# Graph convolution with routed experts: earlier x2 transposes, split statistics, and beta's row added by DMA

## The edit

Beta's row leaves the matmuls. Its product with W2 is formed once, spread over all partitions. D's product gets a fourth column of ones, so that it also counts the nodes of each row; that count times Dn is `vrow`. ACT makes `vadd` as `vrow` times the spread row, four times 128x256 in each step, ahead of the first expert's SiLU, and a third accumulating DMA adds it to xb. The transposes of x2's first half move ahead of the second aggregation's first half. Half of the next x's statistics moves behind the low half of x2 (xtl). In the tail, one sum is formed before an output instead of after it.

```diff
+            def add_v(g):
+                gp.wait_ge(vadd_dn, 4 * g + 4)
+                gp.wait_ge(xb_b, 16 * g + 16)
+                tt(spare_v[:, :], mone[:, 0:1], mone[:, 0:1], ALU.mult)
+                gp.dma_start(xb[:, :, :], vadd[:, :, :], accum_op=ALU.add).then_inc(xb_dn, 16)
...
                     if not ffn:
                         add_x(g)
+                    add_b2(g)
+                    if not ffn:
                         prep_x(g + 1)
-                    add_b2(g)
+                    add_v(g)
...
+            def bias_rows(act, g):
+                act.wait_ge(vrow_dn, g + 1)
+                if isinstance(g, int) and g == 0:
+                    act.wait_ge(bw_rdy, 1)
+                    af(vbb[:, :], bank[6][:, 0:D], ACT.Copy).then_inc(vb_set, 1)
+                    act.wait_ge(vb_set, 1)
+                else:
+                    act.wait_ge(xb_dn, 16 * g)
+                for t in range(CT):
+                    af(vadd[:, t, :], vbb[:, :], ACT.Copy, scale=vrow[:, t:t + 1]).then_inc(vadd_dn, 1)
...
+                if conv and ffn:
+                    bias_rows(act, g)
                 if ffn:
                     expert(act, f, 0)
...
                 TS(dna[:, :], dn[:, :], ksc[:, 0:1], None, ALU.mult).then_inc(d_step, 1)
+                TT(vrow[:, :], dn[:, :], bank[D_BANK][:, 0:CT * 4].rearrange("p (t w) -> p t w", w=4)[:, :, 3],
+                   ALU.mult).then_inc(vrow_dn, 1)
...
                 if prep and ffn:
-                    prep_x_stats(g + 1)
+                    prep_x_stats(g + 1, (0, 1))
                 if ffn:
                     for j in range(2):
                         dve.wait_ge(xt_hi, 2 * f + j + 1)
                         s = slice(256 * j, 256 * j + 256)
                         STT(xtl[:, :, s], bank[XT_BANK[j]][:, :].rearrange("p (k c) -> p k c", k=KD), XS,
                             xth[:, :, s], ALU.mult, ALU.subtract).then_inc(xt_lo, 1)
+                if prep and ffn:
+                    prep_x_stats(g + 1, (2, 3))
...
                     if not ffn:
                         setup_scale_b()
-                        setup_bias(bwcol, D // P, W2, HS, vbparts, vb_dn)
                         d_vector(g)
...
                 last_weigh_y(0)
+                last_sum_y(1)
                 last_out(0)
-                last_sum_y(1)
...
-                mm(b, ones[:, :], vbias[:, :], start=True, stop=False)
                 for k in range(KH):
                     ins = three(b, hnth[:, t, P * k:P * k + P], hntl[:, t, P * k:P * k + P], w2h[:, k, :], w2l[:, k, :],
-                                False, k == KH - 1)
+                                k == 0, k == KH - 1)
...
+            def turned_x2(f, j):
+                pe.wait_ge(x2_dn, 4 * f + CG * j + CG)
+                for k in range(KD):
+                    for t in range(CG):
+                        ins = nc.tensor.transpose(bank[XT_BANK[j]][:, 256 * k + P * t:256 * k + P * t + P],
+                                                  x2[:, CG * j + t, P * k:P * k + P], ident[:, :])
+                ins.then_inc(xt_rdy, 1)
...
-                            ins = mm(bank[D_BANK][:, 4 * t:4 * t + 3], ht16[:, k, P * t:P * t + P], wcur[:, k, :],
+                            ins = mm(bank[D_BANK][:, 4 * t:4 * t + 4], ht16[:, k, P * t:P * t + P], wcur[:, k, :],
...
+                if ffn:
+                    turned_x2(f, 0)
+                if conv:
                     a2_half(g, 0, ffn)
                 if ffn:
-
-                    for j in range(2):
-
-                        pe.wait_ge(x2_dn, 4 * f + CG * j + CG)
-                        for k in range(KD):
-                            for t in range(CG):
-                                ins = nc.tensor.transpose(bank[XT_BANK[j]][:, 256 * k + P * t:256 * k + P * t + P],
-                                                          x2[:, CG * j + t, P * k:P * k + P], ident[:, :])
-                        ins.then_inc(xt_rdy, 1)
+                    turned_x2(f, 1)
                 if conv:
                     a2_half(g, 1, ffn)
```

More of the change, by code:

```diff
@@ L88, in build @@
         ebcol = sb("ebcol", [P, NE * D // P], F32)
-        bwcol = sb("bwcol", [P, D // P], F32)
+        vbb = sb("vbb", [P, D], F32)
         babs = sb("babs", [P, NE * D // P], F32)
[L91 to L94, removed]
         absbuf = sb("absbuf", [P, 2, 1024], F32)
-        W1, W2, VB, EX, EB, OW, RW = range(7)
+        W1, W2, EX, EB, OW, RW = range(6)
         mags = sb("mags", [P, 8], F32)
@@ L114, in build @@
         wr1, wr2 = sb("wr1", [P, N, CT], F32), sb("wr2", [P, N, CT], F32)
-        wparts = sb("wparts", [P, N, CT, 3], BF16)
+        wparts = sb("wparts", [P, N, CT, 4], BF16)
         xin = sb("xin", [P, CT, D], F32)
@@ L122, in build @@
         ht16 = sb("ht16", [P, CT, C], F16)
-        wcur = sb("wcur", [P, CT, 3], BF16)
+        wcur = sb("wcur", [P, CT, 4], BF16)
+        vrow = sb("vrow", [P, CT], F32)
+        vadd = sb("vadd", [P, CT, D], F32)
+        spare_v = sb("spare_v", [P, 1], F32)
         xbn = sb("xbn", [P, CT, 6], F32)
@@ L165, in build @@
         yf = sb("yf", [P, CT, D], F32)
-        wrow_in, a_in, b_in, c_in, vb_row = (sem(n) for n in ("wrow_in", "a_in", "b_in", "c_in", "vb_row"))
+        wrow_in, a_in, b_in, c_in = (sem(n) for n in ("wrow_in", "a_in", "b_in", "c_in"))
         tables, wp_dn, a_max, b_max, c_max = (sem(n) for n in ("tables", "wp_dn", "a_max", "b_max", "c_max"))
@@ L176, in build @@
         a_scale, b_scale, c_scale = (sem(n) for n in ("a_scale", "b_scale", "c_scale"))
-        a_lo, b_lo, c_lo, vb_dn = (sem(n) for n in ("a_lo", "b_lo", "c_lo", "vb_dn"))
-        bw_rdy = sem("bw_rdy")
+        a_lo, b_lo, c_lo = (sem(n) for n in ("a_lo", "b_lo", "c_lo"))
+        bw_rdy, vb_set = sem("bw_rdy"), sem("vb_set")
+        vrow_dn, vadd_dn = sem("vrow_dn"), sem("vadd_dn")
         x_in, adj_in, adjt_in, x1_st, out_st = sem("x_in"), sem("adj_in"), sem("adjt_in"), sem("x1_st"), sem("out_st")
@@ L210, in build @@
         rr_st = sem("rr_st")
-        xn_kept, xb_x, xb_dn = sem("xn_kept"), sem("xb_x"), sem("xb_dn")
+        xn_kept, xb_x, xb_b, xb_dn = sem("xn_kept"), sem("xb_x"), sem("xb_b"), sem("xb_dn")
         w_cur, x2o_set, x2o_dn = sem("w_cur"), sem("x2o_set"), sem("x2o_dn")
@@ L270, in body @@
                     sp.dma_start(xb[:, :, :], xn[:, :, :]).then_inc(xn_kept, 16)
[L271 to L274, removed]
                 if ffn:
@@ L303, in _ @@
             nc.gpsimd.memset(ones4[:, :], 1.0).then_inc(tables, 1)
-            nc.gpsimd.memset(ones[:, :], 1.0).then_inc(tables, 1)
+            nc.gpsimd.memset(wparts[:, :, :, 3], 1.0).then_inc(tables, 1)
             nc.gpsimd.memset(sel[:, :, :], 0.0).then_inc(tables, 1)
-            nc.gpsimd.memset(vbias[:, :], 0.0).then_inc(tables, 1)
             nc.gpsimd.memset(m16[:, :, :], 0.0).then_inc(tables, 1)
             nc.gpsimd.memset(one16[:, :], 1.0).then_inc(tables, 1)
-            gp.wait_ge(tables, 14)
+            gp.wait_ge(tables, 13)
             for m in (ident16, ident):
@@ L316, in _ @@
             for i, part in enumerate((0, NE)):
-                gp.wait_ge(tables, 17 + i)
+                gp.wait_ge(tables, 16 + i)
                 gp.affine_select(out=sel[:, :, :], in_=sel[:, :, :], compare_op=ALU.not_equal, fill=1.0, base=-part,
@@ L360, in add_b2 @@
                 tt(spare_p[:, :], mone[:, 0:1], mone[:, 0:1], ALU.mult)
-                gp.dma_start(xb[:, :, :], b2, accum_op=ALU.add).then_inc(xb_dn, 16)
+                gp.dma_start(xb[:, :, :], b2, accum_op=ALU.add).then_inc(xb_b, 16)
+            def add_v(g):
[3 more added lines that the diff above has]
+                gp.dma_start(xb[:, :, :], vadd[:, :, :], accum_op=ALU.add).then_inc(xb_dn, 16)
             def add_x2(f):
@@ L728, in prep_ht, with prep_x_stats @@
                 TS(ht16[:, :, :], adjtin[:, :, :], 0.0, None, ALU.not_equal).then_inc(ht_made, 1)
-            def prep_x_stats(g):
-                dve.wait_ge(x_in, 16 * g + 16)
-                for t in range(CT):
+            def prep_x_stats(g, tiles=range(CT)):
+                if tiles[0] == 0:
+                    dve.wait_ge(x_in, 16 * g + 16)
+                for t in tiles:
                     v.bn_stats(xbn[:, t, :], xin[:, t, :]).then_inc(xbn_dn, 1)
@@ L791, in setup_mag_b @@
             def setup_mag_b():
-                dve.wait_ge(tables, 17)
+                dve.wait_ge(tables, 16)
                 dve.wait_ge(b_abs, KH + 1)
[L794 to L810, removed]
+                v.reduce_max(mags[:, W2:W2 + 1], absbuf[:, 1, :], X).then_inc(b_mag, 1)
             def setup_scale_b():
                 dve.wait_ge(b_max, 1)
-                done(v.tensor_copy(pmax[:, W2:VB + 1], bank[5][:, 392:394]))
-                setup_scales(slice(W2, VB + 1), True)
+                done(v.tensor_copy(pmax[:, W2:W2 + 1], bank[5][:, 392:393]))
+                setup_scales(slice(W2, W2 + 1), False)
```

(25 more changed lines are left out.)

## What the kernel has to compute

```python
def _L0_gnn_ref(x, adj, W1, b1, gamma, beta, W2, b2):       # x [16,512,256], adj [16,512,512]
    def hypergraph_conv(x, adj, W, b):
        H = (adj != 0).astype(x.dtype)
        w = adj.reshape(N, -1)[:, :C]                        # adj's first row
        xw = jnp.einsum('ncd,hd->nch', x, W)
        Dn = jnp.einsum('nce,ne->nc', H, w)
        Dn = jnp.where(Dn > 0, 1.0 / Dn, 0.0)
        Be = H.sum(axis=1)
        Be = jnp.where(Be > 0, 1.0 / Be, 0.0)
        m = Be[:, :, None] * jnp.einsum('nce,nch->neh', H, xw)
        out = Dn[:, :, None] * jnp.einsum('nce,neh->nch', H, m)
        return out + b
    h = jax.nn.relu(hypergraph_conv(x, adj, W1, b1))
    h = layer_norm(h, gamma, beta)
    return hypergraph_conv(h, adj, W2, b2) + x

def _L0_ffn_ref(x, router_w, router_b, expert_w, expert_b, out_w, out_b, norm_w):
    logits = x @ router_w + router_b
    topw, topi = jax.lax.top_k(logits, 2)
    topw = jax.nn.softmax(topw, axis=-1)                     # mask [t, 4] holds topw at topi
    h = jax.nn.silu(jnp.einsum('td,edh->teh', xf, expert_w) + expert_b)
    out = jnp.einsum('te,teh->th', mask, h) @ out_w + out_b
    y = xf + out
    return norm_w * (y / jnp.sqrt(jnp.mean(y * y, axis=-1, keepdims=True) + EPS))

x = x + _L0_gnn_ref(_layernorm(x), adj, ...)                 # called x1 in the kernel
x = x + _L0_ffn_ref(_layernorm(x), ...)                      # _layernorm(x1) is x2
```

## Where the time went without the edit

| | before |
| --- | --- |
| timed, median of 3 | 759.8 us |
| profiled execution | 757.32 us, span 755.8 us |
| TensorE (PE) busy | 707.7 us, 94% of the span |
| VectorE (DVE) busy | 655.9 us, 87% |
| ScalarE (ACT) busy | 469.8 us, 62% |
| GpSimd (POOL) busy | 266.9 us, 35% |
| chain that ended last | PE 59%, DVE 24%, issue 6%, ACT 4%, DMA 3% |
| granted TensorE clock | 0.990 of full speed |

### One profiled run, no edit

One profiled execution on the slowest core, in us unless ns is written; L12 is line 12 of the kernel. 1 busy time (PEld: TensorE's weight loads), 2 busy tenths in 40 slices (PEclk: granted clock), 3 DMA queues, 4 the chain that ended last, 5 costly groups with the idle time before them and its releaser, 6 DMA issues.

```text
span 755.8 us, 16636 instructions
## 1 busy us (share of the span) xinstructions
PE 707.7 (94%) x5645; PEld 490.0 (65%) x5645; DVE 655.9 (87%) x1564; ACT 469.8 (62%) x906; POOL 266.9 (35%) x639
## 2 busy tenths in 40 slices
PE   4787999999999999999999999999999999999983
PEld 3365684857758585775848576684857668485672
DVE  3878988899998889999888999988898998888777
ACT  4555857566585856658584665858476585846653
POOL 4132424142442515244251524425152443504233
PEclk9989999999999999999999999999999999999997
DMA  8437528184572817457282845728284662717112
GB/s 292 163 54 226 112 77 230 30 240 96 180 153 74 231 31 242 88 185 148 77 228 32 243 86 188 145 82 224 36 249 77 200 133 89 189 28 196 29 29 56
DMA packets 40713, 103.26 MB, mean 137 GB/s; under 512 B 4337, under 2 KB 5489, under 8 KB 40689
## 3 DMA queue, kind: packets, MB, share of 16 engines
q1 hardware_dynamic: 29456, 69.92, 28.2%
q0 software_dynamic: 11232, 33.04, 24.2%
HBM read 69.91 MB, written 16.25 MB: 114 GB/s over the span
## 4 chain that ended last, share of the span: by engine, by line
PE 59%; DVE 24%; issue 6%; ACT 4%; DMA 3%; POOL 1%; SPq 1%; DVEq 1%; POOLq 0%; ACTq 0%
PE bank L1256 15%; PE bank L1258 14%; PE bank L1257 14%; PE bank L1344 4%; PE bank L1343 4%; PE bank L1311 3%; DVE a1l L900 3%; DVE ybn L976 3%; DVE x L970 2%; DVE yf L959 2%; DVE h L724 2%; DVE xtl L1028 2%; DVE xbn L733 2%; DMA x2o<-ob 2%; PE bank L1304 2%
## 5 line engine op out<-in xcount | busy, mean ns | idle before, releaser
L493 ACT ACTIVATE silu<-bank,ebcol,ksc 128x512 f32<-128x512 f32 x120 | 92.5, 771 | 38.6 <-PE bank L1258 38.3
L1256 PE MATMUL bank<-xth,ewh 128*128 128x512 f16 (+1 forms) x272 | 99.6, 366 | 1.4 <-DVE ewl L764 1.4
L1258 PE MATMUL bank<-xth,ewl 128*128 128x512 f16 (+1 forms) x272 | 99.7, 366 | 0.0
L1257 PE MATMUL bank<-xtl,ewh 128*128 128x512 f16 (+1 forms) x272 | 99.7, 366 | 0.0
L371 POOL TENSOR_TENSOR yme<-yms,epsrms 128x4 f32<-128x4 f32 (+1 forms) x17 | 3.4, 200 | 238.8 <-ACT ysq L528 230.9
L1256 PE MATMUL bank<-w2h,hnth 128*128 128x256 f16 x256 | 70.4, 275 | 0.0
L1257 PE MATMUL bank<-w2l,hnth 128*128 128x256 f16 x256 | 70.4, 275 | 0.0
L1258 PE MATMUL bank<-w2h,hntl 128*128 128x256 f16 x256 | 70.4, 275 | 0.0
L511 ACT ACTIVATE hnth<-bank 128x512 f16<-128x512 f32 x64 | 38.0, 594 | 38.1 <-PE bank L1311 38.1
L534 ACT ACTIVATE a1h<-bank,be 128x256 f16<-128x256 f32 x64 | 26.8, 470 | 54.8 <-PE bank L1395 51.5
L637 ACT ACTIVATE uh<-bank,be 128x256 f16<-128x256 f32 x64 | 26.8, 470 | 53.3 <-PE bank L1344 53.3
(11 more groups left out here) (253 smaller groups left out, 2086.9 us busy)
## 6 DMA issues: line engine op xcount, KB each, us to landing
adjin<-adj SPq DMA_DIRECT2D x16, 1024.0 KB, 5.4
adjtin<-adjt SPq DMA_DIRECT2D x16, 1024.0 KB, 6.3
xin<-x SPq DMA_DIRECT2D x16, 512.0 KB, 4.2
xb<-xn SPq DMA_DIRECT2D x16, 512.0 KB, 8.4
xb<-x POOLq DMA_DIRECT2D x16, 512.0 KB, 8.7
xb<-b POOLq DMA_DIRECT2D x16, 512.0 KB, 5.4
out<-x SPq DMA_DIRECT2D x15, 512.0 KB, 6.9
x2o<-ob SPq DMA_DIRECT2D x15, 512.0 KB, 10.4
```

Source lines behind the costliest of these rows:

```text
L493: af(silu[:, i % 4, :], bank[E_BANK[i]][:, :], ACT.Silu, bias=ebcol[:, i:i + 1], scale=ksc[:, 2:3]).then_inc(silu_dn, 1)
L1256: mm(outp, lh, rh, start=first, stop=False)
L1257: mm(outp, lh, rl, start=False, stop=False)
L1258: return mm(outp, ll, rh, start=False, stop=last)
```

## Timing with the edit

Change in run time: -1.1%.

The changed kernel takes 751.62 us (median of 4, 749.5 to 752.34) against 759.66 us for the kernel before beside it: the ratio is 0.9889, with a 95% interval of 0.986 to 0.9919, so it is faster by some 8 us.

A forecast was written before the change was run, and what follows sets the result against it. PE was taken to set the pace (94% busy), with DVE leading the waits up to the router. 0.4 us a step over 15 steps is 6 us, plus some 1.5 us from setup and tail: 752.5 us, range 744.5 to 759.5.

The forecast's parts named there:

- Statistics and transposes move the router forward by 0.55 us a step: Before the router: xtl ends some 0.6 us sooner, transposes fill PE's 0.23 us wait for a1l; 0.55 us counted per step.
- The bias matmul is worth 0.11 us four times a step, of which a part turns into a wait: Removed 256-column matmul: holds PE 0.11 us, four times a step; part of the 0.43 us becomes waiting for hntl.
- The 19 waits that the prediction gave to PE: PE's waits for hntl ahead of 19 of 64, about once a step, into which part of 0.43 us turns.
- Not all arrives, because ScalarE starts xn when the transfer of xn lands; 0.4 us of a step are left: ACT's xn awaits a DMA not brought forward; a step gains about 0.3 us plus the last bias matmul: 0.4 us.
- The slack between the two paths, put at 0.3 us: How late PE was at the last hntl, for which v_tile's last tile waits: about 0.3 us gained per step.
- Shorter setup and reordered tail give 1.5 us: Outside the steps: the shorter setup and the reordered tail together give some 1.5 us.
- ScalarE's new rows just fit, and the third addition lands in time: ACT's rows cost about 2 us in 2.87 us idle around the first SiLU; xb's third addition lands before x1.
- The way to a slower kernel, that these rows push xn back: Late vrow makes ACT's four rows delay xn by 0.4 us beyond PE's gain: 766 us; slower by over 0.3% 0.12.

## Looking back

### Why the prediction was right, and where it missed

**The outcome and its cause.** The kernel went from 759.7 to 751.6 us. A step's length is counted here between two turns of the same row on VectorE, the low half of v's first two tiles; steady steps are the third to the fourteenth. The main cause is that the engines' own part of a step became 0.98 us shorter, from 43.97 to 42.99 us. Both halves of the change have a part in it. With beta's row alone taken out of the matmuls, every steady step took 43.64 to 43.68 us, 0.32 us less; with the transposes and statistics alone moved, the engines' part was 0.64 us shorter (43.33 us, in the one step that the transfer of xn into xb did not hold up). Of the 0.98 us the kernel keeps 0.59: this transfer lands too late for the shorter step. With this transfer and the output bias's issued earlier, all twelve steady steps took 42.98 to 43.00 us and the kernel 746.3 us; the same earlier transfer of xn in the kernel before changed nothing (758.55 against 758.1 us).

**Statistics and transposes move the router forward by 0.55 us a step.** Right, and a little short. PE's waits for the low half of a1 (0.23 us) and of x2 (0.37 us) are gone, and the engines' part of a step shrank by 0.64 us.

**The bias matmul is worth 0.11 us four times a step, of which a part turns into a wait.** Right in kind and size: with the row alone moved a step gained 0.32 us, and PE's weight loads waited 7.8 us for the low half of the transposed h where it had been 5.0 us. The 19 waits that the prediction gave to PE were mostly not its own: 17 of them (5.0 us) were of weight loads, 2 (0.6 us) of the matmuls themselves.

**Not all arrives, because ScalarE starts xn when the transfer of xn lands; 0.4 us of a step are left.** The mechanism was right: ScalarE's wait for this transfer rose from 13.8 to 24.5 us in the kernel that had only the transposes and statistics moved, and after the whole change the transfer is 13% of the chain that ended last (ScalarE's new rows fill part of the wait there, and 5.8 us of it are left). A part of the path behind it runs through PE's matmuls with the router's mask, and not through ScalarE alone. The size was off: a steady step gained 0.59 us. Three small terms were short. The slack between the two paths, put at 0.3 us, was 0.38 us: tanh, which follows that transfer, started 25.61 us into a step on average, the path from it to the next step takes 17.98 us with the bias matmuls (in the kernel with only the transposes and statistics moved), and the engines took 43.97. The path lost 0.16 us (17.82 after) and not the 0.11 of one matmul. And tanh itself started 0.08 us earlier (25.53). Together that is 0.62 us; 0.59 were kept, as in three of the twelve steps the engines' 42.99 us were the longer path. The slack differed by step, from 0.0 to 0.6 us, as tanh started at 25.35 to 25.97 us.

**Shorter setup and reordered tail give 1.5 us.** Wrong, also in sign. The setup alone did get shorter, 45.08 us in place of 47.70, but not in every execution: with the same setup it was 45.04 us with the row alone moved and 46.92 to 47.80 us in three other kernels, in two of which the granted clock was 0.50 for some 7 us between 14 and 23 us. At the end of the first step the whole change was no further than before: 95.45 us against 94.95, and 96.27 to 97.16 us in those three (92.96 us with the row alone moved). The first step grew from 47.25 us to 49.4 to 50.4 us in the kernels with the whole change. There the second half of the statistics now stands ahead of the low half of the experts' weights on VectorE, for which PE waits 2.08 us in place of 1.43, and that alone makes 0.65 us (47.90 us with only the transposes and statistics moved). The rest goes with TensorE's clock, below. The tail's new order gained nothing: with the old one VectorE's last row came 40.5 us after the last step, with the new one 40.6 us. The program also ended later behind its last store, 5.1 us after its issue where it had been 3.8. So setup and ends cost about 1.9 us in the profiled execution (-2.62 + 3.12 + 0.07 + 1.3), where a gain of 1.5 us had been forecast, and the steps from the third on gained 7.8 us where 6 us had been forecast for all: the two misses offset each other, and that the timed total came within 1 us of the forecast is in part luck.

**ScalarE's new rows just fit, and the third addition lands in time.** Both held. The four rows take 1.71 us where about 2 us were put down for them, and ScalarE still waited 0.48 us for the transfer of xn behind them. With this transfer issued earlier in both kernels, tanh started 24.93 us into a step with these rows and 25.02 us without them. VectorE never waited for xb when it formed x1.

**The way to a slower kernel, that these rows push xn back.** It did not come about, for the same reason.

### What to carry to other kernels

Here the steps that the engines alone bounded were the same to 0.02 us (43.96 to 43.98, and 42.98 to 43.00 us), and those that waited for a transfer were not (42.99 to 43.94 us). A transfer that ends near the engines' path can be the next bound: compare, step by step, when the transfer lands with when its user would be free, and read the slack from all steps, not from one. A gain of the engines then showed as steps that began to vary. The order in which one engine issues its transfers was a cheap place to win that back: issuing first what is waited for first was worth 5 us here (751.6 to 746.3).

### What the runs showed of the hardware

TensorE's clock fell in the first step, which it had not done there before. The windows of the trace (length, then busy time and instructions of PE, PE's weight loads, DVE, ACT and POOL, then the granted clock, the DMA share and GB/s), the kernel before:

```profile
66.00:70.00 4.00, 3.67 (x21) 1.98 (x19) 2.52 (x7) 3.91 (x6) 0.00 (x0) 1.00 0.92 311
70.00:73.00 3.00, 1.46 (x28) 1.05 (x29) 2.86 (x6) 0.30 (x1) 0.00 (x0) 1.00 0.99 404
```

The kernel after:

```profile
66.00:70.00 4.00, 1.35 (x27) 0.78 (x25) 3.94 (x5) 1.48 (x4) 0.00 (x0) 0.87 1.01 413
70.00:73.00 3.00, 2.68 (x7) 1.04 (x8) 2.83 (x16) 1.69 (x4) 1.20 (x3) 0.50 0.05 18
```

From 69 to 75 us it ran at 1.2 GHz in place of 2.4: the expert matmuls of 512 columns, ahead of which PE had waited 2.08 us for the experts' weights, then followed each other in 0.43 us where it is 0.22 us elsewhere. The page "TensorE: Matmul & The Clock Gate" of the Trainium skill gives 426.7 and 215.7 ns at 512 columns for these two levels, in its section "Wait — 56ns, not 53.3ns?", and the trace agrees. The first twelve of them took 5.1 us (from 70.32 to 75.41 us), where at 0.22 us each it would be 2.6. The step took 50.37 us; with the transposes and statistics alone moved, PE waited the same 2.08 us there, the clock stayed at 1.00, and the step took 47.90 us. So some 2.5 us of the first step go with the clock, and the wait alone doesn't decide whether it falls. What does was not tried. In three other kernels with the whole change it fell there for some 3 us, and the step took 49.4 us.

In the five kernels that add the row by a third accumulating transfer the program ends 5.1 to 5.2 us after the issue of its last store, and 3.8 us in the three without it. No row shows what takes this time; it stays open.
